# An audio tower: four batches in one unrolled program instead of two turns of a loop over batch pairs

**Profiler page.** The page is one execution under the profiler, slowest core; times in us unless marked ns, Lnnn a source line. Parts: engine busy times, 40 slices in busy tenths (PEclk is TensorE's granted clock), DMA queues, the critical chain, the costliest instruction groups (busy, mean ns, idle before and its releaser), DMA issues. The chain is left out here.

```text
span 1356.6 us, 21998 instructions
## 1 busy us (share of the span) xinstructions
PE 994.5 (73%) x7750; PEld 761.2 (56%) x7750; DVE 752.8 (55%) x2110; ACT 507.9 (37%) x1323; POOL 224.6 (17%) x201
## 2 busy tenths in 40 slices
PE   0043398985999999761589995899999519979992
PEld 0033144545866666761244565766667519879891
DVE  3933477535677776351578525777775473223334
ACT  0021055572466665030155661566664002222220
POOL 3722000003400000030000002400000004444440
PEclk9997699997989999875799997899999759999996
DMA  2627900002300000129700012300000448999996
GB/s 92 176 62 102 122 2 2 2 2 56 88 1 1 1 1 1 50 72 129 72 2 2 2 25 46 74 1 1 1 1 1 104 115 198 245 226 253 251 239 155
DMA packets 86044, 101.05 MB, mean 74 GB/s; under 512 B 13519, under 2 KB 68995, under 8 KB 85952
## 3 DMA queue, kind: packets, MB, share of 16 engines
q1 hardware_dynamic: 75519, 85.81, 30.2%
q0 software_dynamic: 6912, 11.78, 3.7%
q10 hardware_dynamic: 3521, 2.26, 0.7%
HBM read 73.02 MB, written 16.94 MB: 66 GB/s over the span
## 5 line engine op out<-in xcount | busy, mean ns | idle before, releaser
L805 PE MATMUL region<-big 116*128 116x420 bf16 (+1 forms) x960 | 180.9, 290 | 101.9 <-DMA big<-parts_d 56.7
L1164 DVE TENSOR_REDUCE mx<-region 105x1 f32<-105x525 f32 x240 | 160.2, 700 | 127.4 <-PE region L805 118.0
L805 PEld LDWEIGHTS region<-big 116*128 116x128 bf16 (+1 forms) x960 | 81.0, 101 | 202.0 <-DMA big<-parts_d 57.3
L1021 ACT ACTIVATE pt<-region 105x525 f32<-105x525 f32 x240 | 140.1, 609 | 119.5 <-PE region L805 102.4
L924 PE MATMUL region<-big 128*105 128x105 f32 (+3 forms) x576 | 173.5, 398 | 3.9 <-ACT v L1051 3.9
L1587 PE MATMUL region<-x_xT,x_w_gu 96*128 96x128 f32 x1152 | 141.5, 280 | 12.2 <-DMA x_w_gu<-in_w_gate_up 9.6
L1214 DVE TENSOR_REDUCE nm<-region 105x1 f32<-105x105 f32 (+4 forms) x240 | 115.7, 483 | 58.0 <-PE region L926 55.5
L1253 POOL TENSOR_TENSOR rstd<-var,neg_half 105x5 f32<-105x5 f32 x16 | 20.9, 1304 | 762.4 <-DVEq L1095 402.9
L1587 PEld LDWEIGHTS region<-x_xT,x_w_gu 96*128 96x128 f32 x1152 | 134.0, 194 | 20.9 <-issue 20.9
L793 PE MATMUL region<-xT,w_qkv 96*128 96x175 f32 (+1 forms) x624 | 103.6, 328 | 7.0 <-DVE hid L1192 4.2
L1527 DVE TENSOR_TENSOR x_hidden<-region,x_act_g 128x128 f32<-128x128 f32 x144 | 42.0, 292 | 118.7 <-ACT x_act_g L1409 118.7
(11 more groups left out here) (174 smaller groups left out, 1639.3 us busy)
## 6 DMA issues: line engine op xcount, KB each, us to landing
x_w_gu<-in_w_gate_up SPq DMA_DIRECT2D x48, 576.0 KB, 11.3
x_w_dn<-in_w_down SPq DMA_DIRECT2D x48, 288.0 KB, 10.2
big<-parts_d SPq DMA_DIRECT2D x48, 196.9 KB, 11.6
attn<-attn SPq DMA_DIRECT2D x72, 131.2 KB, 2.3
parts_d<-attn SPq DMA_DIRECT2D x16, 295.3 KB, 14.9
x_y_in<-pair_y_d SPq DMA_DIRECT2D x8, 393.8 KB, 8.7
x_in<-in_x SPq DMA_DIRECT2D x4, 562.5 KB
hid<-kept_d SPq DMA_DIRECT2D x4, 393.8 KB, 4.6
```

The lines of the kernel that those rows point to most:

```text
L805: ins = nc.tensor.matmul(slots[:, lo:hi, 0:P], wide, tiles[:, lo:hi, :], start=True, stop=False, skip_group_check=True)
L1021: ins = nc.scalar.activation(probs[n % 3][0:P, hl, :].rearrange("p (t n) -> p t n", n=P), tiles(src), ACT.Exp, scale=SLOPES[g * GH + hl])
L1164: nc.vector.tensor_reduce(mx[j][:, h, i:i + 1], tiles(src), AX.XY, ALU.max)\
```

**Old kernel.**

- median of 3 runs: 1347.0 us (1336.71 to 1350.3)
- profiled execution: 1358.69 us, span 1356.6 us
- TensorE matmul busy: 994.5 us (73%)
- VectorE busy: 752.8 us (55%)
- ScalarE busy: 507.9 us (37%)
- GpSimd busy: 224.6 us (17%)
- mean granted TensorE clock: 0.906

**Reference program.**

```python
scores = jnp.einsum('bnd,do->bn', x, w) + b[0]                  # 750 tokens
_, idx = jax.lax.top_k(scores, 525)
h = jnp.take_along_axis(x, idx[:, :, None], axis=1)

n = layernorm(h)                                                # first attention
q, k, v = split(n @ w_qkv.T + b_qkv)                            # 12 heads of 16
a = softmax(q @ k.T * scale + bias)                             # bias = -slope[head] * |i - j|
h = h + (a @ v) @ w_proj.T + b_proj

x = layernorm(h)                                                # causal block
q, k, v = split(rms_norm(x, norm1_w) @ w_qkv)                   # 12 heads of 64; 3 of keys and values
a = softmax(where(causal, rope(q) @ rope(k).T / 8, min))
y = x + (a @ v) @ w_out

z = rms_norm(y, norm2_w)                                        # experts
p, e = top_k(softmax(z @ w_router), 2)
out = h + y + sum of p * ((silu(z @ gate[e]) * (z @ up[e])) @ down[e])
```

**Patch.** The loop over turns goes: four batches stand in one program and one `ORDER`. The operands are split into three groups of 4 heads, each loaded by itself (`loads`), when the same group of the batch before has been used. Of the buffers of the attentions (queries, keys, operands, `attn`) there is one set now; the step functions are cut into halves. Batch b+1's first norm and its parts, batch b-1's rotations and batch b-2's last steps are merged into batch b's first attention; the chain between the attentions of batch b stands in the second attention of batch b-1 (that of batch 0 in batch 1's first attention), in region 3.

```diff
+def first_attention(b):
+    m, w = maxima(b), weights(b)
+    return m[:AHEAD] + merged(w[:BESIDE_MAXIMA], m[AHEAD:]) + w[BESIDE_MAXIMA:]
...
+def pairs_beside(b, side):
+    out, side = [], list(side)
+    for s in pairs(b):
+        out.append(s)
+        if s[0] == "pair_take" or s[0] == "causal" and s[3:] in ((0, 0), (0, 2), (1, 3)):
+            out += side[:1]
+            side = side[1:]
...
+def between(b):
+    return to_tokens(b) + [GAP] + after_sums(b)
+
+def beside(b):
+    early, late = [], []
+    if b >= 2:
+        early += finish_first(b - 2)
+    if b == 1:
+        early += between(0)
+    a = rotations(b - 1) if b >= 1 else []
+    c = finish_rest(b - 2) if b >= 2 else []
+    c += norm_in(b + 1) + parts_steps(b + 1) if b + 1 < B else []
+    if b == B - 2:
+        c.insert(len(finish_rest(0)), ("load_rows", b + 1))
+    late += merged(a, c) if len(a) > len(c) else merged(c, a)
+    return early + late
+
+ORDER = [("load_rows", b) for b in range(B - 1)] + norm_in(0) + parts_steps(0) + loads(0) + norm_in(1)
+ORDER += merged(first_attention(0), beside(0)[len(norm_in(1)):]) + loads(1)
+ORDER += merged(first_attention(1), beside(1)) + loads(2)
+ORDER += pairs_beside(0, between(1))
+ORDER += merged(first_attention(2), beside(2)) + loads(3)
+ORDER += pairs_beside(1, between(2))
+ORDER += merged(first_attention(3), beside(3))
+ORDER += pairs_beside(2, between(3))
+ORDER += finish_first(2) + rotations(3)
+ORDER += pairs_beside(3, finish_rest(2))
+ORDER += finish_first(3) + finish_rest(3)
+ORDER = [s for s in ORDER if s != GAP]
+
+IN_PAIRS = {s for b in range(1, B) for s in between(b)} | {*finish_rest(2)}
...
-        with nc.Fori(0, B // 2) as turn:
-          with nc.Block() as block:
...
+                    elif kind == "load":
+                        g, = w
+                        for s in parts_out:
+                            sp.wait_ge(s, 16 * (2 * NK // NPARTS) * (b + 1))
+                        if b:
+                            wait_filled(sp, ("exp", b - 1, g, T - 1, GH - 1))
...
-          nc.all_engine_barrier(sems_to_clear=range(sems[0].num, sems[-1].num + 1))
```

The products by channels (`qk_split`, `rotate`) now take 263 columns in two banks instead of 175 in three:

```diff
-                    for c in range(NCH):
+                    for c in range(2):
...
-                            ins = nc.tensor.matmul(dst[0:rows, c * CS:c * CS + CH], lhs[:, k, :],
-                                                   rhs[:, k, c * CH:(c + 1) * CH], start=(k == 0), stop=(k == NK - 1))
+                            ins = nc.tensor.matmul(dst[0:rows, c * 512:c * 512 + HALF_ROW], lhs[:, k, :],
+                                                   rhs[:, k, c * HALF_ROW:(c + 1) * HALF_ROW], start=(k == 0), stop=(k == NK - 1))
```

In the sort, a batch's scores were transposed, stored to DRAM and loaded to all partitions; now TensorE spreads them by transposes of a broadcast column, VectorE weighs batch b+1 ahead of ranking batch b, and a batch of `x` is loaded in two pieces, 112 partitions and 13:

```diff
-                    sp.dma_start(score_d[b * T_IN:(b + 1) * T_IN, :], score_t[b][:, :]).then_inc(scores_out, 16)
...
-                    sp.dma_start(all_scores[:, b, :], src.broadcast_to([P_IN, NIN])).then_inc(scores_back[b], 16)
...
+                    for lo, hi in ((0, EVEN), (EVEN, P_IN)):
+                        sp.dma_start(x_in[lo:hi, b * T_IN:(b + 1) * T_IN, :],
+                                     a["x"][b].rearrange("(t p) c -> p t c", p=P_IN)[lo:hi]).then_inc(x_loaded[b], 16)
...
+                for b in range(B):
+                    if b + 1 < B:
+                        weigh(b + 1)
+                    rank_tokens(b)
...
+                        ins = nc.tensor.transpose(region[b][0:P_IN, at:at + P_IN],
+                                                  score[:, n:n + 1].broadcast_to([P_IN, P_IN]),
+                                                  ident[0:P_IN, 0:P_IN])
```

More of the change, by code:

```diff
@@ L299, in _, with weigh @@
                 link = chain(dve, dve_self)
-                dve.wait_ge(tok_in, 32)
-                for b in range(B):
-                    dve.wait_ge(x_loaded[b], 16)
+                half = T_IN // 2
+                def weigh(b):
+                    dve.wait_ge(x_loaded[b], 32)
                     for t in range(T_IN):
@@ L309, in _, with rank_tokens @@
                         .then_inc(scores_ready, 1)
[L310 to L320, removed]
+                def rank_tokens(b):
+                    dve.wait_ge(scores_ready, b + 1)
+                    dve.wait_ge(scores_taken, b + 1)
                     for t in range(T_IN):
@@ L367, in _ @@
                 pool.wait_ge(scattered, 16 * NB)
-def both(*kinds):
-    return [(k, j) for k in kinds for j in range(2)]
+ROWS_LAG = 3
+GAP = ("gap",)
 def merged(x, y):
@@ L386, in merged, with halves, maxima, weights @@
     return out
-ROWS_LAG, LAST_MAXIMA = 3, 40
-def maxima():
+def halves(kind, b):
+    return [(kind, b, i) for i in range(2)]
+def maxima(b):
     out, late = [], []
[L396 to L403, removed]
-    return out + late
[L407 to L420, removed]
+    for g in range(NG):
+        for n in range(GH * T):
+            if n == ROWS_LAG:
+                out += late
+            out.append(("row_max", b, g * GH + n // T, n % T))
+        out.append(("max_parts", b, g))
+        late = [("max_rows", b, g)]
+    return out + late
+def weights(b):
     out = []
@@ L435, in weights @@
             if g and k == 1 and hl == 0:
[L436 to L446, removed]
+                out.append(("group_end", b, g - 1))
+    return out + [chunk(NG * T - 1, c) for c in range(len(SUM_CHUNKS))] + [("group_end", b, NG - 1)]
@@ new lines, in loads, with to_tokens, after_sums, rotations @@
+def loads(b):
+    return [("load", b, g) for g in range(NG)]
+def to_tokens(b):
+    return [("sums_out", b, t) for t in range(T)]
+def after_sums(b):
+    return (halves("turn_o", b) + [GAP] + halves("proj1", b)
+            + [("norm2_stats", b), GAP, ("norm2", b), ("norm2_rms", b), GAP, ("rms2", b), GAP] + halves("turn2", b))
+def rotations(b):
+    n = NPAIR + HKV
+    out = [GAP, ("rotate", b, 0), ("rotate", b, 1)]
+    for m in range(2, n):
+        out += [("rotate", b, m), ("rot_add", b, m - 2)]
+    return out + halves("v2", b) + [("rot_add", b, n - 2), ("rot_add", b, n - 1), ("split_keys", b)]
@@ L447, in pairs, with finish_first, finish_rest @@
+def finish_first(b):
+    return halves("out2", b)
+def finish_rest(b):
+    return ([("rms3_stats", b), GAP, ("rms3", b), GAP] + halves("turn3", b)
+            + [("store_rows", b), GAP, ("route_logits", b), GAP, ("store_logits", b)])
+def pairs(b):
+    out = []
+    for u in range(NPAIR):
         for x in range(2):
             for i in range(T):
-                out.append(("causal", j, u, x, i))
-                if n and (x, i) == PAIR_END:
-                    out.append(("pair_end", *every[n - 1]))
@@ L452, in pairs @@
[L452 to L471, removed]
+                out.append(("causal", b, u, x, i))
@@ new lines, in pairs @@
+                if u and (x, i) == (0, T - 1):
+                    out.append(("pair_end", b, u - 1))
+                if u and (x, i) == (1, 1):
+                    out.append(("pair_take", b, u - 1))
+    return out + [("pair_end", b, NPAIR - 1), ("pair_take", b, NPAIR - 1)]
+def pairs_beside(b, side):
[5 more added lines that the diff above has]
+            side = side[1:]
+    assert not side
+    return out
@@ L509, in numbered, with uses @@
     return {s: n + 1 for n, s in enumerate(steps)}
-def uses(order):
+def uses():
     count, place = [0] * 4, {}
-    def use(key, r):
+    scores, seen, after_scores, before_pairs = 0, [0] * 4, {}, {}
+    turn = 0
+    for s in ORDER:
+        key = r = None
+        if s[0] in ONE_USE:
+            key, r = s, 3 if s in IN_PAIRS else turn % 3
+            turn += r < 3
+        elif s[0] == "part" and s[3:] == (0, 0):
+            key, r = ("sum", *s[1:3]), 3
+        elif s[0] == "pair_end":
+            key, r = s, 3
+        elif s[0] == "causal":
+            scores += 1
+            if s[2:] == (0, 0, 0):
+                before_pairs[s[1]] = list(count)
+        if key is None:
+            continue
         count[r] += 1
         place[key] = (r, count[r])
[L521 to L542, removed]
+        if r < 3 and seen[r] < scores:
+            after_scores[key] = seen[r] = scores
+    return place, after_scores, before_pairs
 def tower(nc, a, region, keep, kept_d, parts_d, moe_in_d, res_d, logit_d):
@@ L604, in tower @@
+        rest = [prs[:, i * EVEN_KEEP:(i + 1) * EVEN_KEEP] for i in (5, 6)]
         probs = [t[:, 0:GH, :] for t in pt]
@@ L632, in tower @@
         turned_last, taken_last = sem("turned_last"), sem("taken_last")
-        stored = sem("stored")
-        pad_clear = es.enter_context(nc.semaphore("to_pad_clear"))
+        stored = [sem(f"stored{b}") for b in range(B)]
+        logit_out = [sem(f"logit_out{b}") for b in range(B)]
+        pad_clear = sem("pad_clear")
         VAR = numbered("norm1_stats", "norm2_stats", "norm2_rms", "rms3_stats")
@@ L686, in summed, with causal_before @@
             else:
-                r, n = place[("sum", step[1], step[2])]
-                eng.wait_ge(filled[r], n)
+                wait_filled(eng, ("sum", *step[1:3]))
```

(120 more changed lines are left out.)

599 lines of the change are left out of this document (318 added, 281 removed).

**Forecast.** TensorE was taken to set the pace of both attentions, so only its idle and half-clock time could be gained. Terms summed to -129 + 38 = -91 us, giving 1255 us, between 1205 and 1305; faster by over 1% 0.87.

**Outcome.** The kernel now needs 2.3% more time.

The changed kernel takes 1373.27 us (median of 4 runs, 1366.9 to 1384.8) against 1343.67 us for the kernel before on the same chip: a ratio of 1.0231, with a 95% interval of 1.0132 to 1.0329. It is slower, by about 2%. The profiled execution has a span of 1376.9 us, 20.3 us over the one before.

A forecast was written before the change was run, and what follows sets the result against it.

The forecast's parts named there:

- The chain's steps between score tiles: In the second attentions: steps of the chain between the attentions, put between score tiles, would stall TensorE's fixed order, costing about 20 us.
- the gain of 30 us: Products that ran at a clock of 0.67 to 0.89, and maxima filled with other work, would together give -30 us.
- 35 us at the second turn's start: While the second loop turn prepares its batches TensorE idles at low clock; running this preparation inside attentions gives about -35 us.
- 12 for the first turn's tail: Turn 0's tail and the barrier go under later work, an estimated -12 us.
- 15 for the load of the first operands: In turn 0 the 20 us wait for loads is cut: one batch stored, a third of the operands enough to begin; -15 us.
- 25 between the attentions: Chain between the attentions, idle about 20 us a turn: three of four chains hidden, the last rotations not; -25 us.
- A new wait of 18 us: Batch 1's operands, stored at the end of batch 0's first attention, make TensorE wait about 18 us for its row maxima.
- The ranking was to begin 12 us earlier: The ranking, beginning at 31.71 us though first scores exist at 13.79, begins about 12 us earlier, giving -12 us.
- The strongest way to a slower time: Some 33 chain steps in the pairs each break the score, maximum, exponential, turn ring by 3 to 4 us: 110 us back, about 1365.

**Why the prediction was wrong.**

It forecast 1255 us, faster by 7%, and the kernel became 2% slower (1373.3 against 1343.7 us). The main cause is that TensorE now waits in many short pieces in the four first attentions, each of which is one batch with other batches' steps merged in, and that many of these waits were paid twice, since the clock fell behind them. Over the whole tower (the stage with both attentions), gaps over 5 us between matmuls fell from 118.1 to 23.7 us, but gaps of 0.4 to 5 us rose from 50.8 us (58 of them) to 124.3 us (103), and 80 us of these lie in the first attentions, where the kernel before had 11. Matmul busy time rose from 791.1 to 833.4 us, with 138.4 us of it in place of 69.3 at 1.2 GHz; if a product takes twice as long there, the clock makes about 35 of these 42 us, an estimate.

Two steps failed, and a third and smaller one stands among the points below. The first is the price of the new short waits. "The chain's steps between score tiles will stall TensorE's fixed order, about 20 us in all" was the only term for them. In the second attentions, where these steps stand, the gaps of 0.4 to 5 us grew by 13 us (20 to 33), so that their idle time was sized about right; the first attentions, for which the sum put nothing, brought 69 us more (11 to 80). The second is the gain of 30 us from products that would leave the low clock and from maxima that would be filled with other work. The opposite came: 42 us more of matmul time, and eight new waits for the maxima. With one batch at a time, the exponentials of a group of heads stand in TensorE's order just behind the maxima that must first go through VectorE, TensorE, ScalarE and a DMA: 24.8 us in eight waits. In the kernel before, the partner batch covered ten of these twelve returns, and the other two (24.5 us) were waits behind the operand loads. Putting six more row maxima ahead of a batch's first exponentials, with nothing else changed, took these eight waits away and brought the kernel to 1341.0 us, 0.9992 (0.9956 to 1.0028) of the kernel before: 32 us less, of which the tower's trace shows 25 (18 us less idle time in gaps of 1.5 to 5 us, 8 us less matmul time, 1 us more elsewhere). So one class of short waits, by itself, is about as large as the whole loss. What the rest of the short waits would give back was not tried. With the neighbours' steps taken out of the first attentions, those of two batches still held 15 and 13 us of short gaps, so that by estimate over half of the 80 us come with the single batch and not with the merging.

That the waits bring the half clock was shown on the kernel before. With 24 waits of 2.4 us put into its second attentions it took 1430.7 us against 1342.9, with 11 stretches at half clock for the 12 waits of one loop turn where there had been 2; with repeated products at the same tiles in place of the waits the clock stayed at 1.00 in the windows where the waits had brought it to 0.83 to 0.91. Waits of 1.2 us at these tiles cost 40 us in all and brought 6 more stretches for 24 waits. In the changed kernel itself the waits follow each other closely, and one of them alone can't always be named: at 488.6 us the clock fell behind two waits of 1.34 and 1.13 us and a microsecond ahead of one of 2.97 us. The Trainium skill ("TensorE: Matmul & The Clock Gate", section "HAM oscillation — how this bites in real kernels") tells of a kernel that waits for a DMA between short bursts of matmuls and starts every burst at the low clock; the waits of 2.4 us agree with it here, those of 1.2 us only in part.

Point by point, the other steps:

- The long waits: 35 us at the second turn's start, 12 for the first turn's tail, 15 for the load of the first operands and 25 between the attentions were to go, 87 us in all. The gaps over 5 us fell by 94 us, so this step held.
- A new wait of 18 us for the second batch's operands was forecast and did not come. The group of 4 heads that is needed first is loaded while the batch before works on its other groups, and TensorE went from the one batch to the other at 218.5 us without a wait for a load.
- The ranking was to begin 12 us earlier and give as much: the first scores are counted from 18.4 us on and not from 31.7, and the tower begins at 68 us and not 78. But the gain of 10 us was lost at once, and this step failed too: the load of the first batch now stands behind six loads of constant operand rows and takes 12.6 us from issue to landing where it took 3.5, so the first norm starts at 87.0 us where it started at 82.6. That the six loads are the reason was not tested. In the timeline of the changed kernel (SPq is the queue that issues DMAs):

```profile
68.18 0.30 SPq L782 DMA_DIRECT2D aq<-in_dist_q  x1
...
74.39 8.39 SPq L790 DMA_DIRECT2D hid<-kept_d  x3
86.99 1.40 DVE L1261 BATCH_NORM_STATS2 stats<-hid 105x6 f32<-105x192 f32 x5 [18.47 <-DMA hid<-kept_d]
```

- The strongest way to a slower time, 33 chain steps in the pairs that cost 3 to 4 us each and 110 us in all, gave about 1365 us, near the 1373 measured, but that is chance: the pairs took 104 us with the chain and 86 without it, which makes 54 us for three chains, their own products included. With the three chains put behind the pairs the kernel took 1402.1 us, so hiding them is worth 29 us.
- Merging the neighbours' steps into the first attention is worth about 21 us (1394.1 us without it), with intervals that just overlap. In the worst merged stretch, batch 2's first attention, it hid 12 us: the stretch took 156 us, and the same steps one after the other 84 and 84 us.

**What to carry to other kernels.**

Work that is merged into another stage's fixed order is hidden in full only if no step of it makes the bottleneck engine wait; so count its gaps by size before and after, and not their sum alone. A wait of a few microseconds on TensorE can cost half as much again in slower matmuls (12 waits of 2.4 us cost 26.4 us of gaps and 16.0 us of matmul time here), which a profile shows as more busy time for the same work and a clock under 1. When a loop over pairs is taken apart, look for the chains that the partner had covered (here the maxima's way back into the operands) and give TensorE a few independent steps in exactly that place.

**What the runs showed that was not expected.**

A first attention of one batch, with nothing merged into it, had a mean clock of 0.88, with three waits for the maxima in each: the single batch, not only the merging, makes short waits.

The products that were repeated in place of the waits had been sized by a misreading. One of them, fp32 with 315 columns, had been put at 0.35 us, but the trace of the kernel before shows it as two records, with 0.53 us from the first one's start to the start of what follows:

```profile
420.50 0.70 PE L924 MATMUL region<-big 128*105 128x315 f32 x2
421.03 0.21 PE L926 MATMUL region<-future,identb 105*105 105x105 bf16 x1
```

With eight more of it at the same place, the nine products (18 records) took 4.94 us.
